# The order of the ramp between the LSTM and the second graph layer, and the sum of the two halves of H split into two parts

### Which function is being tuned?

```
# x: (B=64, T=128, D=128)
h = relu(adj @ (x @ Wg0 + bg0));  h = relu(adj @ (h @ Wg1 + bg1))      # per batch
for p in 1..4:                       # an LSTM over windows of p positions
    wins = h cut into T//p windows of p positions
    h[:, idx*p + p-1, :] = last hidden state of LSTM_p over each window
x = layernorm(x + h)                 # "x1" in the kernel
agg = A_hat @ x                      # second graph layer, per batch
hid = relu(batchnorm(agg @ W1.T + b1))                 # 256 wide
out = batchnorm(hid @ W2.T + b2)
x = layernorm(x + out)
```

### What was edited?

- The h_sum tiles become the chunks of x1 itself, one for each chunk, in place of two tiles of their own.
- The sum of H_hi and H_lo is split: the three positions of four that p = 4 doesn't write are summed for all 16 chunks during the first pair of p = 4 (the first four at once, then two behind each state of a slot); the fourth position is summed when it is final.
- GpSimd computes the early chunks' scale and shift two at a time, ahead of the rows that it normalises itself.
- VectorE adds the early residual of slot 1 ahead of that slot's cell update, and no longer does chunk 4's residual and statistics ahead of the last state.
- ScalarE normalises chunk 2 ahead of the last step's first tanh, and chunk 3 ahead of the wait for the last states; the load of the Sqrt table comes behind both.
- TensorE does the first turns, aggregations and W1 products in another order.

```diff
-        h_sum = [gnn2.tile(f"h_sum{k}", [128, NB, T]) for k in range(SLOTS)]
+        h_sum = [x1[:, c * NB:(c + 1) * NB, :] for c in range(CHUNKS)]
...
 (ScalarE, LSTM)
                         if x > 0:
+                            if q == LAST and step == p - 1:
+                                before_first_tanh()
                             tanh_of_cell(x - 1, step)
...
 (VectorE, LSTM)
                             new_state(x - 1, step)
+                        if x > 0 and early_chunk(q, step, x) is not None:
+                            early_res(early_chunk(q, step, x), gate_bank_of(x, I))
                         if step > 0:
                             cell_update(x, step)
-                        if early_chunk(q, step, x) is not None:
+                        if x == 0 and early_chunk(q, step, x) is not None:
                             early_res(early_chunk(q, step, x), gate_bank_of(x, I))
                         if x > 0:
                             split_state(x - 1, step)
-                    if q == LAST and step == p - 1:
-                        before_last_state()
                     new_state(SLOTS - 1, step)
...
 (GpSimd)
+            def sum_positions(c, steps):
+                here = batches_of(c)
+                summed = h_sum[c].rearrange("p b (w s) -> p w s b", s=SKIPS)[:, :, steps, :]
+                hi, lo = (h[:, :, here].bitcast(F32).rearrange("p (w s) b -> p w s b", s=SKIPS)[:, :, steps, :] for h in (H_hi, H_lo))
+                return nc.gpsimd.tensor_tensor(summed, hi, lo, ALU.add)
+            def sum_unwritten(c):
+                step, slot = divmod((c - 4) // 2, SLOTS)
+                if c < 4:
+                    for y in range(SLOTS):
+                        pool.wait_ge(state_out[y], STEPS_BEFORE[LAST - 1])
+                elif c % 2 == 0:
+                    pool.wait_ge(state_out[slot], STEPS_BEFORE[LAST - 1] + step + 1)
+                sum_positions(c, slice(0, SKIPS - 1)).then_inc(unwritten_summed, 1)
+            def sum_written(c):
                 wait_final_states(pool, c)
-                need(pool, hT_made, c + 1 - SLOTS)
-                nc.gpsimd.tensor_tensor(h_sum[k][:, :, :].rearrange("p b t -> p t b"), H_hi[:, :, batches_of(c)].bitcast(F32),
-                                        H_lo[:, :, batches_of(c)].bitcast(F32), ALU.add).then_inc(hsum_out, 1)
+                pool.wait_ge(unwritten_summed, c + 1)
+                sum_positions(c, slice(SKIPS - 1, SKIPS)).then_inc(hsum_out, 1)
...
+            for c in range(CHUNKS):
+                sum_unwritten(c)
+            for c in range(SUMMED_EARLY):
+                if c == 2:
+                    pool.wait_ge(state_out[1], STEPS_BEFORE[LAST] + 1)
+                sum_written(c)
+            for first in range(0, EARLY, SLOTS):
+                for c in range(first, first + SLOTS):
+                    early_rstd(pool, c, c % RING)
+                    ln_shift(pool, c, c % RING)
+                for c in range(first, first + SLOTS):
+                    normalise_rows(c)
...
 (TensorE)
-            for c in range(EARLY - AGG2):
-                aggregate(c)
-            for j in range(EARLY, CHUNKS + HIDDEN):
+            aggregate(0)
+            turn(EARLY)
+            aggregate(1)
+            turn(EARLY + 1)
+            hidden(0)
+            hidden(1)
+            aggregate(2)
+            turn(EARLY + 2)
+            aggregate(3)
+            for j in range(EARLY + 3, CHUNKS + HIDDEN):
                 first_pass(j)
...
 (ScalarE, second layer; the table load stood at its beginning)
-            for j in range(EARLY, CHUNKS):
+            act_aggregated(act, 1)
+            act_ln_end(act, EARLY - 1)
+            act.wait_ge(eps_made, 1)
+            nc.scalar.activation(warm[:, :], eps[:, :], ACT.Sqrt)
+            for y in range(SLOTS):
+                act.wait_ge(state_out[y], STEPS_BEFORE[-1])
+            for h in range(HALVES):
+                evacuate_hidden(0, h)
+            ln_root(act, EARLY, EARLY % RING)
+            act_aggregated(act, 2)
+            for j in range(HIDDEN + 1, CHUNKS):
                 first_pass(j)
...
+                act_lstms(act, among_first_gates=last_p1_tanh, after_step=early_normalise, before_first_tanh=lambda: act_ln_end(act, EARLY - 2),
+                          before_last_tanh=lambda: act_aggregated(act, 0))
...
-                          before_last_state=lambda: dve_first_pass(dve, EARLY + LN))
-                dve_gnn2(dve, EARLY + LN + 1)
+                dve_gnn2(dve, EARLY + LN)
```

More of the change, by code:

```diff
@@ L225, in build @@
             sem(n) for n in ("eps_made", "bn_root", "bn_step", "bn1_done", "bn2_done"))
-        hsum_out, hT_made, res_out = sem("hsum_out"), sem("hT_made"), sem("res_out")
+        unwritten_summed, hsum_out, hT_made, res_out = sem("unwritten_summed"), sem("hsum_out"), sem("hT_made"), sem("res_out")
         half_made, early_var_out, early_rstd_out = sem("half_made"), sem("early_var_out"), sem("early_rstd_out")
@@ L542, in pe_early_turn @@
             for b in range(NB):
-                last = nc.tensor.transpose(gate_bank_of(x, I)[:, b * D:(b + 1) * D], h_sum[c % SLOTS][:, b, :], ident[:, :])
+                last = nc.tensor.transpose(gate_bank_of(x, I)[:, b * D:(b + 1) * D], h_sum[c][:, b, :], ident[:, :])
             last.then_inc(hT_made, 1)
@@ L604, in pe_lstms, with act_lstms @@
                                 pe_early_turn(pe, q, step, x)
-        def act_lstms(act, among_first_gates, after_step, before_last_tanh):
+        def act_lstms(act, among_first_gates, after_step, before_first_tanh, before_last_tanh):
             for q, (p, chunks) in enumerate(PAIRS):
@@ L637, in act_lstms, with dve_lstms @@
                         after_step(step)
-        def dve_lstms(dve, after_first_cell, after_first_step, early_res, early_stats, before_last_state):
+        def dve_lstms(dve, after_first_cell, after_first_step, early_res, early_stats):
             for q, (p, chunks) in enumerate(PAIRS):
@@ L717, in build @@
         SCALED_AHEAD = 2
+        SUMMED_EARLY = CHUNKS // 2
         hT_bank, agg2_bank, o_bank = bank[4:6], bank[6:8], bank[4:8]
@@ L879, in pool_gnn2, with normalise_rows @@
                 nc.gpsimd.memset(bst[n][:, 6 * JOINED[n]:6 * JOINED[n] + 1], float(JOINED[n] * COLS)).then_inc(counts_made, 1)
-            def sum_of_halves(c):
-                k = c % SLOTS
+            def sum_positions(c, steps):
[12 more added lines that the diff above has]
+            def sum_written(c):
                 wait_final_states(pool, c)
-                need(pool, hT_made, c + 1 - SLOTS)
-                nc.gpsimd.tensor_tensor(h_sum[k][:, :, :].rearrange("p b t -> p t b"), H_hi[:, :, batches_of(c)].bitcast(F32),
-                                        H_lo[:, :, batches_of(c)].bitcast(F32), ALU.add).then_inc(hsum_out, 1)
+                pool.wait_ge(unwritten_summed, c + 1)
+                sum_positions(c, slice(SKIPS - 1, SKIPS)).then_inc(hsum_out, 1)
             def normalise(c):
+                ln_shift(pool, c, c % RING)
+                normalise_rows(c)
+            def normalise_rows(c):
                 k = c % RING
-                ln_shift(pool, c, k)
                 mine = x1[:, c * NB + POOL1.start:c * NB + POOL1.stop, :]
@@ L905, in third_pass @@
                     ln_shift(pool, CHUNKS + c, c % RING)
[L907 to L914, removed]
+            for c in range(CHUNKS):
[7 more added lines that the diff above has]
+                    early_rstd(pool, c, c % RING)
+                    ln_shift(pool, c, c % RING)
+                for c in range(first, first + SLOTS):
+                    normalise_rows(c)
             for j in range(EARLY + LN_END, CHUNKS + LN_END):
-                if j < CHUNKS:
-                    sum_of_halves(j)
+                if SUMMED_EARLY <= j < CHUNKS:
+                    sum_written(j)
                 normalise(j - LN_END)
@@ L926, in first_pass, with hidden @@
             def first_pass(j):
-                c = at_chunk(j, HIDDEN)
-                if c is not None:
+                hidden(j - HIDDEN)
+                turn(j - TURN)
+                aggregate(j - AGG2)
+            def hidden(c):
+                if c < CHUNKS:
                     k = c % SLOTS
@@ L936, in first_pass, with turn @@
                         nc.tensor.matmul(hid_bank[k][h][:, :], w1T[:, h, :], agg2[c], start=True, stop=True).then_inc(hid_made, 1)
-                c = at_chunk(j, TURN)
-                if c is not None:
+            def turn(c):
+                if c < CHUNKS:
                     k = c % SLOTS
@@ L942, in first_pass @@
                     for b in range(NB):
-                        last = nc.tensor.transpose(hT_bank[k][:, b * D:(b + 1) * D], h_sum[k][:, b, :], ident[:, :])
+                        last = nc.tensor.transpose(hT_bank[k][:, b * D:(b + 1) * D], h_sum[c][:, b, :], ident[:, :])
                     last.then_inc(hT_made, 1)
-                aggregate(j - AGG2)
```

(13 more changed lines are left out.)

### What did one profiled run look like?

One profiled execution on the slowest core, in us unless ns is written; L12 is line 12 of the kernel. 1 busy time (PEld: TensorE's weight loads), 2 busy tenths in 40 slices (PEclk: granted clock), 3 DMA queues, 4 the chain that ended last, 5 costly groups with the idle time before them and its releaser, 6 DMA issues.

```text
span 419.0 us, 6055 instructions
## 1 busy us (share of the span) xinstructions
PE 403.2 (96%) x2023; PEld 320.2 (76%) x2023; DVE 346.3 (83%) x789; ACT 296.3 (71%) x545; POOL 88.2 (21%) x170
## 2 busy tenths in 40 slices
PE   8999999999999999999999999999988999999991
PEld 8999999987878889999998788877865665344561
DVE  2689998899978778688786677799996999898996
ACT  1566666778668666685766555863688999897597
POOL 2655010000000000000000000033774784000582
PEclk9999999999999999999999999999999999999998
DMA  6423110000100000000000000001101220000045
GB/s 194 148 102 100 52 42 11 2 0 2 50 0 2 0 1 2 0 2 1 0 2 0 2 1 0 2 1 50 52 6 55 92 77 26 0 0 0 25 179 201
DMA packets 9038, 15.48 MB, mean 37 GB/s; under 512 B 1200, under 2 KB 2736, under 8 KB 9008
## 3 DMA queue, kind: packets, MB, share of 16 engines
q1 hardware_dynamic: 7488, 12.41, 9.0%
q0 software_dynamic: 656, 2.10, 1.4%
q10 hardware_dynamic: 864, 0.59, 0.5%
HBM read 10.90 MB, written 4.19 MB: 36 GB/s over the span
## 4 chain that ended last, share of the span: by engine, by line
PE 72%; DVE 15%; ACT 8%; issue 3%; DMA 1%; ACTq 0%; DVEq 0%; POOL 0%; POOLq 0%
PE bank L561 9%; PE bank L563 9%; PE bank L562 9%; PE bank L573 5%; PE bank L976 5%; PE bank L575 5%; PE bank L574 5%; PE bank L337 3%; ACT normed L793 3%; PE bank L346 3%; PE bank L329 3%; DVE st L751 3%; PE bank L361 3%; PE bank L321 3%; PE bank L322 3%
## 5 line engine op out<-in xcount | busy, mean ns | idle before, releaser
L615 ACT ACTIVATE gate<-bank,gate_bias 128x512 f32<-128x512 f32 (+1 forms) x182 | 114.7, 668 | 50.4 <-PE bank L575 50.4
L561 PE MATMUL bank<-H_hi,w_hi 128*128 128x512 f32 (+1 forms) x182 | 71.0, 390 | 1.7 <-DVE res L1141 0.9
L563 PE MATMUL bank<-H_hi,w_lo 128*128 128x512 f32 (+1 forms) x182 | 70.5, 387 | 0.0
L562 PE MATMUL bank<-H_lo,w_hi 128*128 128x512 f32 (+1 forms) x182 | 70.5, 387 | 0.0
L885 POOL TENSOR_TENSOR h_sum<-H_hi,H_lo 128x512 f32<-128x512 f32 x16 | 21.6, 1352 | 225.0 <-DVE H_lo L679 217.7
L647 DVE TENSOR_TENSOR cell_in<-gate,gate 128x512 f32<-128x512 f32 (+1 forms) x32 | 21.5, 671 | 34.2 <-ACT gate L615 34.2
L573 PE MATMUL bank<-state_hi,w_hi 128*128 128x512 f32 (+1 forms) x128 | 49.0, 383 | 0.0
L575 PE MATMUL bank<-state_hi,w_lo 128*128 128x512 f32 (+1 forms) x128 | 48.8, 381 | 0.0
L574 PE MATMUL bank<-state_lo,w_hi 128*128 128x512 f32 (+1 forms) x128 | 48.7, 380 | 0.0
L621 ACT ACTIVATE cell_tanh<-cell 128x512 f32<-128x512 f32 (+1 forms) x50 | 30.6, 611 | 19.4 <-DVE cell L657 18.1
L393 ACT ACTIVATE p_gate<-bank,gate_bias 128x512 f32<-128x512 f32 x48 | 32.3, 689 | 15.1 <-PE bank L323 15.0
(11 more groups left out here) (124 smaller groups left out, 826.5 us busy)
## 6 DMA issues: line engine op xcount, KB each, us to landing
xr<-in_x_dram SPq DMA_DIRECT2D x16, 256.0 KB, 2.5
out_dram<-normed SPq DMA_DIRECT2D x15, 256.0 KB, 2.0
xs<-in_x_turned_dram SPq DMA_DIRECT2D x14, 256.0 KB, 2.5
w_nat<-in_Wih_dram POOLq DMA_DIRECT2D x4, 256.0 KB, 3.1
w_nat<-in_Whh_dram POOLq DMA_DIRECT2D x3, 256.0 KB, 3.1
xs<-in_x_turned_dram ACTq DMA_DIRECT2D x2, 128.0 KB, 3.4
xs<-in_x_turned_dram SPq DMA_DIRECT2D x2, 128.0 KB, 3.7
wg<-in_Wg_dram SPq DMA_DIRECT2D x2, 64.0 KB, 3.2
```

Of the source, the lines that this page charges most:

```text
L561: nc.tensor.matmul(ps, w_hi[p - 1][0][:, g, :], in_hi, start=True, stop=False)
L562: nc.tensor.matmul(ps, w_hi[p - 1][0][:, g, :], in_lo, start=False, stop=False)
L563: last = nc.tensor.matmul(ps, w_lo[p - 1][0][:, g, :], in_hi, start=False, stop=step == 0)
L615: nc.scalar.activation(gate[x][g][:, 0:n], gate_bank_of(x, g)[:, 0:n], FUNCS[g], bias=gate_bias[:, j:j + 1]).then_inc(gates_out[x], 1)
```

### How fast was the old version?

| what | PE | DVE | ACT | POOL |
|---|---|---|---|---|
| busy in the span of 419.0 us | 403.2 | 346.3 | 296.3 | 88.2 |
| busy in 280 to 290 (last LSTM pair) | 9.09 | 9.83 | 4.46 | 2.90 |
| busy in 310 to 320 (ramp) | 7.39 | 6.60 | 8.27 | 5.13 |
| busy in 340 to 350 (steady state of the first pass) | 10.00 | 9.90 | 10.00 | 6.57 |

### What was expected?

TensorE was taken to bound the LSTMs, and ScalarE, without a gap, the first pass behind the ramp. Terms -1.6 - 0.9 + 0.4 = -2.1 us gave 418.9 us, 8 times in 10 between 417.7 and 420.4.

### Faster or slower?

Change in run time: -0.82%.

The changed kernel takes 418.13 us (median of 5 runs, 417.79 to 418.16) against 421.08 us for the kernel before on the same chip: 2.95 us less, ratio 0.9918 (95% interval 0.9901 to 0.9935). The forecast was 418.9 us, 2.1 us less. The profiled execution took 418.02 us with a span of 415.8 us, 3.2 us less than before.

A forecast was written before the change was run, and what follows sets the result against it.

The forecast's parts named there:

- The step that failed: Splitting GpSimd's sum of H's halves: no gain in the steady state, and 0.4 us charged for contention.
- the steady state's turns: Turns where TensorE and ScalarE are full anyway; taking GpSimd's sum off them was to gain nothing.
- contention: First p = 4 pair: sixteen sums of about 1.0 us beside VectorE's work, charged at only 0.4 us.
- just absorbed by TensorE: Last pair: VectorE's subtraction beside two sums took 1.63 us, usually 0.69; TensorE was said to absorb such a delay.
- the strongest way to the other side: Six paced double sums each delay the split 0.5 us past TensorE's slack, 3 us in all; about 421.5 us; slower 0.08.
- TensorE's wait for the residual: LSTM: the early residual put ahead of the cell update removes TensorE's single wait for it, 0.9 us.
- The ramp's order: Ramp before the first evacuation: evacuation 0.8 us earlier, 1.25 us less behind it, some 0.4 us lost to overlaps: about 1.6 us.
- the main piece: ScalarE in the ramp: chunk 3's normalisation, 1.25 us, moved from behind the wait for the state's halves to ahead of it.
- behind the ramp nothing changed: First pass behind the ramp: ScalarE has no gap, one chunk every 3.01 us, so nothing there changes.

### Why the forecast had the direction right and the cause wrong

**The main cause is the divided sum.** Put alone into the kernel before, it brings 2.45 us of the 2.95 (418.87 against 421.32 us). All the rest of the change without it brings about 1.0 us (420.19 against 421.23). It takes GpSimd's whole sums of H, 1.35 us each, out of the last LSTM pair and the ramp. In the kernel before, VectorE was busy 28.36 of the 30 us from 278 to 308, so it had hardly a gap in which to make up for the operations that the sums in that pair stretched, by about 1 us each. In the first pair of p = 4, where three quarters of the sums' work now lie, VectorE is stretched too: it was busy 22.77 of the 35 us from 233 to 268, and is now busy 32.23. But there it had gaps. Over the whole span VectorE is even busier than before (351.6 us against 346.3).

**The step that failed: the divided sum was booked with no gain and a cost of 0.4 us.** The forecast said that it takes GpSimd off the steady state's turns, "nothing", and saw contention only as a cost in the first p = 4 pair. It had the evidence for a gain in hand: in the kernel before, VectorE's subtraction beside two running sums took 1.63 us where 0.69 is usual. That delay was called "just absorbed by TensorE". TensorE absorbed it there, but VectorE did not get the time back. It reached the next step late, the last step's first tanh waited 1.00 us for its cell, and the ramp behind it came that much later. With the divided sum alone in the kernel before, that tanh started 3.98 us behind the step's first gate instead of 5.09, and the stretch from that gate to the second chunk's evacuation fell from 15.80 to 14.62 us. That the divided sum brings this is measured; the link from chunk 4's and 5's sums to this tanh is read from the traces, as no run moved these two alone.

The cost was there, but smaller than booked, and paid back: in the first pair of p = 4, TensorE's second step came 0.23 us late (the gates of its third step start at 251.13 instead of 250.90). The third step cost nothing more (262.37 against 262.14), so the delay of 0.5 us at each double sum, which the forecast named as the strongest way to the other side, didn't come. By 277.9 the two kernels were level again (277.92 and 277.96); by the traces, because a stall that the old sums caused at the beginning of the last pair had gone.

**TensorE's wait for the residual: right in size, wrong in cause.** The forecast put TensorE's wait of 0.9 us for an early residual down to the place of that residual in VectorE's order. The wait did go: the stretch from the first gates of the last pair's second step to those of its third, 13.28 us before, takes 12.14. But it stayed short with the old order and the divided sum (12.14 us, kernel 418.10), and with the new order and whole sums (12.13), and came back only with both undone (13.27). Either part removes the wait. Beside the divided sum the reorder was worth nothing that could be measured; with whole sums it brought 0.63 us (420.19 against 420.82). The rows of the kernel before show why:

```profile
280.59 1.32 POOL L885 TENSOR_TENSOR h_sum<-H_hi,H_lo 128x512 f32<-128x512 f32 x1 [5.42 <-PE bank L543]
...
280.78 1.67 DVE L657 TENSOR_TENSOR cell<-cell,cell_in 128x512 f32<-128x512 f32 x1
...
283.80 1.58 POOL L885 TENSOR_TENSOR h_sum<-H_hi,H_lo 128x512 f32<-128x512 f32 x1 [1.89 <-PE bank L543]
...
284.18 1.75 DVE L654 TENSOR_TENSOR cell<-gate,cell 128x512 f32<-128x512 f32 x1
...
286.56 0.68 DVE L1141 TENSOR_TENSOR res<-bank,xr 128x512 f32<-128x512 f32 x1
...
287.39 0.47 PE L561 MATMUL bank<-H_hi,w_hi 128*128 128x512 f32 x1 [0.91 <-DVE res L1141]
```

Ahead of the residual, two VectorE operations ran beside a whole sum and lost about 1 us each, 2 us against a wait of 0.91.

**The ramp's order: real, but it needed the divided sum.** The forecast gave it 1.6 us alone. With whole sums and the residual's old place the new ramp gained 0.39 us of 15.80 (420.82 us, no measurable difference from before). With the residual's new place and whole sums it gained nothing (15.76). The reason is again GpSimd's sums. Chunk 6's ran beside the last state's cast, which took 1.38 us instead of 0.43, so the state was written as late as before (its halves were done 13.14 us behind the step's first gate, before 12.74), and the first evacuation waited 0.56 us for it. Chunk 2's normalisation, now ahead of the first tanh, waited 0.62 us for GpSimd, and the square root 0.61 us for chunk 4's statistics, which now stand behind the state. On top of the divided sum the ramp's orders bring 0.81 us (14.62 to 13.81). Of the orders, given the rest, VectorE's weighs most: with chunk 4's residual and statistics ahead of the last state again the kernel took 419.26 us, 1.13 more. ScalarE's, which the forecast took for the main piece (1.25 us for one normalisation ahead of a wait), is worth 0.62 us in the ramp. When it was undone alone, ScalarE got one gap of 0.65 us, behind a product that TensorE's new order wants early. That TensorE's old order would have spared this gap is not shown.

**What was right:** behind the ramp nothing changed. The second chunk's evacuation starts 3.16 us earlier, and the last store is issued at 413.29 instead of 416.45 us, 3.16 earlier as well. The three terms of the forecast, -1.6 for the ramp, -0.9 for the wait and +0.4 for contention, measured -2.0, -1.15 and about 0. That the first two lie so near is partly luck: 1.18 of the 2.0 came from the divided sum, which was booked with nothing, and the wait would have gone without the reorder.

**How the contention looks.** VectorE operations that read two tensors from SBUF, and its casts in SBUF, stretch while GpSimd sums: 1.67, 1.75, 1.63 us instead of 0.69, and 1.38 instead of 0.43. Those with one operand in PSUM do not. In the kernel with whole sums and the new orders, an early residual lay wholly under a sum and kept its 0.68 us:

```profile
284.12 1.58 POOL L887 TENSOR_TENSOR x<-H_hi,H_lo 128x512 f32<-128x512 f32 x1 [1.89 <-PE bank L543]
...
284.50 0.68 DVE L1164 TENSOR_TENSOR res<-bank,xr 128x512 f32<-128x512 f32 x1
```

In the steady state of the kernel before, the statistics of hid, which read one tensor, took 0.68 us under sums of 1.27 us and 0.67 behind them; there the sums' going gained nothing, as the forecast said. The Trainium skill, "SBUF — State Buffer", section "SBUF: two separate sides", says that GpSimd and those VectorE operations that read two inputs from SBUF, or run in a mode that uses two ports, share one pair of ports as an exclusive lock, "not a bandwidth split", and that the later of the two waits for the whole instruction. The trace agrees: the cast that took 1.38 us began at 313.58 under a sum that ended at 314.67, and ended at 314.96, 0.29 us behind it; the two operations of 1.67 and 1.75 us shown above ended 0.54 and 0.55 us behind their sums, which is most of their usual 0.69. It goes the other way too: the sum at 283.80 began under a VectorE operation that ended at 284.25, and took 1.58 us instead of 1.27.

### What carries over to other kernels?

Work moved off a busy stretch can be worth more than work reordered within it, even when the engine that does it is nearly idle there, and even when it disturbs its neighbour in the new place too, if the neighbour has gaps there. Look in the trace for operations of the same line that take twice their usual time, and see what ran beside them. A delay that the bounding engine absorbs at once is not gone; follow the delayed engine to the next place where somebody waits for it. And a forecast that adds up parts should ask of each whether it still pays without the others: here the orders alone brought at most 1.0 us, the sum alone 2.45, and one wait of 0.9 us would have gone by either of two parts.

### What did the runs show of the hardware that was not expected?

The divided sum is not cheaper by its quarter. On GpSimd, the sum over three of every four positions (128x384 elements) took 1323 ns on average (1.23 us in the shortest pairs, 2.46 for two), against 1352 ns (1.27 us in the steady state) for the whole 128x512; the remaining 128x128 took 540 ns (0.46 in the steady state). The forecast's estimate for the first was 1.0 us. GpSimd's busy time rose from 88.2 to 95.9 us, and the kernel became faster all the same.
